# Eight-fold combine rows in the scratch of a four-layer mixture-of-experts kernel

## The chip, the cores and the metric

The kernel runs on the eight NeuronCores of one Trainium2 chip. Each core computes an eighth of the batch with the same program and the same weights; the cores exchange nothing. The metric is the device time of the slowest core in microseconds (us). Before the change it is 268.85 us, the median of three runs (268.83 to 269.45).

## The reference

`x` has shape (64, 64, 128), `ctx_768` (64, 64, 96). Four layers follow each other, each a gated cross-attention and a gated mixture of experts (a layer's two halves are added to `x`, scaled by a tanh of a gate). The change touches the experts of the first two layers, L0 and L1:

```
# L0: 32 experts of width 64, the best 6 of 4 of 8 groups, weights combine (T, 32), and one shared expert
def expert_step(acc, inp):
    gu, dn, c = inp
    g = xf @ gu[:I].T
    u = xf @ gu[I:].T
    o = jax.nn.silu(g) * u @ dn.T
    return (acc + c[:, None] * o, None)
# L1: 8 experts of width 256, the best 2, weights cw (T, 8), and a shared one
eo = jax.nn.silu(g) * u
moe_out = jnp.einsum('te,teh,ehd->td', cw, eo, w2)
```

Every token passes through every expert; the combine weight, zero for experts that are not chosen, scales the expert's hidden values (which is the same as scaling its output).

## The kernel before

A core has 8 sequences of 64 tokens, four tiles of 128 tokens. They are worked in two groups of two tiles, 256 tokens each. The phases are A0, F0, A1, F1, A2, F2, A3, F3: attention (A) and experts (F) of the layers L0 to L3, each for group 0 and group 1. Each compute engine runs an order that is written out by hand (`TENSOR_ORDER`, `SCALAR_ORDER`, `VECTOR_ORDER`, `POOL_ORDER`): a word such as `upF0.0` takes one step of that stage's program. Engines meet at semaphores alone, and an engine that waits in one step holds all steps behind it. In the order of TensorE the experts of one group lie between attention steps of the other.

In F0 a chunk is a pair of experts with 64 hidden values each, so that 128 partitions are full: 17 chunks, the first of them shared, 16 routed. In F1 a chunk is half an expert: 18 chunks, two shared. A chunk goes through these steps:

- TensorE, `experts_up_tensor`: gate and up matmuls into a PSUM bank (lines 1663 and 1664), in three banks by turns; it waits until the chunk that used the bank before has its product.
- ScalarE, `experts_scalar`: a tanh (line 1736). VectorE, `experts_vector`: two products (lines 1785 and 1792).
- POOL, `experts_pool`: the product with the combine row (line 1772), for routed chunks alone.
- TensorE, `experts_down_tensor`: four matmuls into the sum of all chunks (line 1689); it waits for the product of its chunk.

The combine rows reach line 1772 by way of the scratch in HBM. The routing's weights are turned to one row of 256 tokens for each expert, and VectorE copies them to `cw_rows` (line 1992). `spread_weights` on SP stores the rows (line 588), waits for the store (line 592), and reads them back into `V.c`, every row broadcast over the partitions that its expert has in the chunk (line 598). F0 has 32 rows: the upper and the lower 64 partitions of `V.c` have the even and the odd experts, 16 rows each. F1 has 8 rows, each over 128 partitions. `V.c` is 2 MB for F0 and 1 MB for F1, and one buffer serves all, so from the second spread on SP waits as well until the products of the spread before are made. Before the change F0's store is two DMAs of 16 KB; its reads are four pieces of four rows, each of two DMAs of 256 KB, one for each half of the partitions. F1 has one store of 8 KB and two reads of 512 KB. POOL waits for a piece where its first row is used (lines 1768 to 1770).

SP issues all DMAs, in one order (`sync_program`, lines 532 to 579): inputs and L0's experts; the spread of F0's group 0; L1's experts (`load_experts`, line 543, 3.5 MB); the spread of F0's group 1; the spread of F1's group 0; when F0's down matmuls have ended, L2's and L3's experts; the spread of F1's group 1; the output. A wait on SP holds every later DMA.

Of the kernel before, what the change touches and what calls it, by code (L numbers as in the profile page):

```python
# [7 lines left out]
F32 = mybir.dt.float32  # L8
# [8 lines left out]
P = 128  # L17
# [3 lines left out]
GROUPS = 2  # L21
TG = TILES // GROUPS
GC = TG * P
EPS = 1e-5
A0, F0, A1, F1, A2, F2, A3, F3 = PHASES = range(8)
# [10 lines left out]
EXPERTS = {F0: 32, F1: 8, F2: 8, F3: 4}  # L36
# [3 lines left out]
ROUTED = {p: CHUNKS[p] - SHARED[p] for p in CHUNKS}  # L40
SPREADS = {F0: 16, F1: 8, F2: 8}
PRODS = 14
SPREAD_PIECES = {F0: 4, F1: 2}
YCS, YSS = 4, 4
BATCHES = (0, 1), (1, 3), (3, 5), (5, 7), (7, 8)
HID3 = 256
# [178 lines left out]
def allocate(nc, ctx, A, out):  # L225
    K = Kernel()
    K.A, K.out = A, out

    def sb(name, shape, dt=F32):
        return ctx.enter_context(nc.sbuf_tensor(name, shape, dt))  # L230

    def signal(name, counts):
        return Signal(ctx.enter_context(nc.semaphore(name)), counts)

    def once(name):
        return ctx.enter_context(nc.semaphore(name))

    def per(n, *phases):
        return {p: n for p in phases}

    K.ln = {}
    for name, phases in (("attention", ATTENTION), ("expert", EXPERT)):
        L = Kernel()
        L.steps = signal(f"{name}_ln_steps", {p: LN_STEPS[p] for p in phases})
        each = per(1, *phases) | ({F3: TG} if F3 in phases else {})
# [10 lines left out]
        for p in phases:  # L256
# [37 lines left out]
    K.ys_made = signal("ys_made", {F2: ROUTED[F2] - 1})  # L294
    K.ycT_psum = signal("ycT_psum", {F2: len(BATCHES)})
    K.yc_made = signal("yc_made", {F2: len(BATCHES)})
    K.c_stored = signal("c_stored", {F0: 32, F1: 16})
    K.c_loaded = {p: [[once(f"c_loaded_{p}_{g}_{i}") for i in range(SPREAD_PIECES[p])] for g in range(GROUPS)]
                  for p in SPREAD_PIECES}
    K.down_done = signal("down_done", CHUNKS | {F3: N3})  # L300
    K.logits_psum = signal("logits_psum", per(1, *EXPERT))
# [81 lines left out]
    K.ys = [sb(f"ys_{i}", [P, TG, D]) for i in range(YSS)]  # L383
    K.forms = sb("forms", [P, E3 * D])
    K.cw_rows = sb("cw_rows", [32, GC])
    K.scratch = {p: nc.dram_tensor(f"c_scratch_{p}", (GROUPS, EXPERTS[p], GC), F32, kind="Internal").ap()
                 for p in SPREAD_PIECES}

    K.diag = sb("diag", [P, HP])
# [33 lines left out]
    x, c = K.w_x[:, :], K.w_c[:, :]  # L423
# [89 lines left out]
def half(x):  # L513
    return slice(SEQ * x, SEQ * (x + 1))


def tiles(g):
    return range(TG * g, TG * (g + 1))
# [6 lines left out]
def previous(p, g, among):  # L525

    order = [(q, h) for q in among for h in range(GROUPS)]
    i = order.index((p, g))
    return order[i - 1] if i else None


def sync_program(nc, sp, K):
    A = K.A

    def load(dst, name, sem):
        sp.dma_start(dst, A[name]).then_inc(sem, 16)

    def load_experts(p):

        J, n = CHUNKS[p], PIECES[p]  # L540
        for i in range(n):
            lo, hi = (x * J // n * 3 * P for x in (i, i + 1))
            sp.dma_start(K.raw[p][:, lo:hi], A[f"experts_{p}"][:, lo:hi]).then_inc(K.experts_loaded[p], 16)

    load(K.ctx[:, :, :], "ctx", K.ctx_loaded)
    load(K.X[:, :, :], "x", K.x_loaded)
    load(K.w_first_c[0:DC, :], "w_first_c", K.first_c_loaded)
    load(K.cols[:, :], "columns", K.columns_loaded)
    load(K.w_first[:, :], "w_first", K.first_loaded)
    sp.dma_start(K.rows[:, :], A["rows"].to_broadcast([P, N_ROWS])).then_inc(K.rows_loaded, 16)  # L550
    load(K.cT[A1][0:DC, :], "ctxT", K.ctxT_loaded)
    load(K.w_c[0:DC, :], "w_c", K.w_c_loaded)
    load(K.router[:, :], "router", K.router_loaded)
    load_experts(F0)
    load(K.w_x[:, :], "w_x", K.w_x_loaded)
    mask = A["mask"].rearrange("(t b) k -> b t k", b=2)
    for x in range(2):
        sp.dma_start(K.mask_words[half(x), :, :], mask[x:x + 1].to_broadcast([SEQ, TILES, SEQ // 4]))\
            .then_inc(K.mask_loaded, 16)
    spread_weights(nc, sp, K, F0, 0)  # L560
    sp.wait_ge(K.k3T_psum, 1)
    load_experts(F1)
    spread_weights(nc, sp, K, F0, 1)
    spread_weights(nc, sp, K, F1, 0)
    sp.wait_ge(K.down_done.sem, K.down_done.ended(F0, 1))
    load_experts(F2)
    load(K.w1, "experts_up_3", K.experts_loaded[F3])
    load(K.w2, "experts_down_3", K.experts_loaded[F3])
    spread_weights(nc, sp, K, F1, 1)

    out_v = K.out.rearrange("(t b) s d -> (b s) t d", b=2)
    done = K.ln[F3].x_done
    for g in range(GROUPS):
        for i, t in enumerate(tiles(g)):
            sp.wait_ge(done.sem, done.value(F3, g, i + 1))
            sp.dma_start(out_v[:, t, :], K.X[:, t, :]).then_inc(K.stored, 16)

    sp.wait_ge(K.mask_loaded, 32)
    sp.wait_ge(K.stored, 16 * TILES)


def spread_weights(nc, sp, K, p, g):

    V, E, n = K.v[p], EXPERTS[p], SPREAD_PIECES[p]
    sp.wait_ge(K.cwT_ready.sem, K.cwT_ready.value(p, g, 1))
    m = 2 if p == F0 else 1
    for x in range(m):
        sp.dma_start(K.scratch[p][g][x * E // m:(x + 1) * E // m, :], K.cw_rows[x:E:m, :]).then_inc(K.c_stored.sem, 16)
    before = previous(p, g, (F0, F1))
    if before:  # L590
        sp.wait_ge(K.hid_made.sem, K.hid_made.ended(*before))
    sp.wait_ge(K.c_stored.sem, K.c_stored.ended(p, g))
    rows, each = K.scratch[p][g], SPREADS[p] // n
    for i in range(n):
        for x in range(m):
            part = half(x) if m == 2 else slice(0, P)
            first = x * SPREADS[p] + i * each
            sp.dma_start(V.c[part, i * each:(i + 1) * each, :],
                         rows[first:first + each, :].unsqueeze(0).to_broadcast([P // m, each, GC]))\
                .then_inc(K.c_loaded[p][g][i], 16)  # L600


def x_ready(engine, K, p, g):
# [961 lines left out]
def expert_of(p, j):  # L1565

    r = j - SHARED[p]
    return r // 2 if p == F1 else r
# [12 lines left out]
def chunk_number(p, g, j):  # L1581

    return sum(CHUNKS[q] for q in CHUNKS for _ in range(GROUPS) if q < p) + g * CHUNKS[p] + j
# [170 lines left out]
def experts_pool(nc, pool, K, p, g):  # L1754
    V, SH = K.v[p], SHARED[p]
    for j in range(SH, CHUNKS[p]):
        r = expert_of(p, j)
        if p == F2:
            if r == 0:
                continue  # L1760
            yield
            if r == 1:
                pool.wait_ge(K.route_steps.sem, K.route_steps.ended(p, g))
            rows_scaled(pool, K, g, r).then_inc(K.ys_made.sem, 1)
            continue
        yield
        pool.wait_ge(K.prod_made.sem, K.prod_made.value(p, g, j + 1))
        piece, fresh = divmod(r, SPREADS[p] // SPREAD_PIECES[p])
        if fresh == 0 and (p == F0 or (j - SH) % 2 == 0):
            pool.wait_ge(K.c_loaded[p][g][piece], 32 if p == F0 else 16)  # L1770
        prod = V.prod[chunk_number(p, g, j) % PRODS]
        pool.tensor_tensor(prod, prod, V.c[:, r, :], ALU.mult).then_inc(K.hid_made.sem, 1)  # L1772

# [779 lines left out]
```

## Time and profile before

| | |
|---|---|
| median of three runs | 268.85 us |
| the profiled execution | 269.14 us |
| its span on the slowest core (core 3) | 267.4 us |
| TensorE matmul, busy | 243.1 us, 91% |
| VectorE, busy | 194.2 us, 73% |
| ScalarE, busy | 111.8 us, 42% |
| POOL, busy | 105.9 us, 40% |

The span is from the first to the last instruction of a core; the profiled execution took 1.74 us more than its longest span. Busy times are shares of one core's span and overlap each other. Waits are put down to the engine or DMA whose semaphore came last; the chain of waits is followed back from the last instruction. The granted clock is TensorE's, as a share of 2.4 GHz; the lower level, 1.2 GHz, is 0.50. Times of a DMA "to landing" count from the start of its issue to its semaphore.

### The profile page before, as it was taken

How to read it: one execution, taken by the hardware profiler on the slowest of the kernel's cores; microseconds unless marked ns; L12 is line 12 of the kernel's file. 1: busy time of each engine (PE TensorE's matmuls, PEld its weight loads, DVE VectorE, ACT ScalarE, POOL GpSimd, SP SyncE). 2: the span in 40 equal slices, each digit the busy share in tenths (PEclk: the TensorE clock that was granted, in tenths of full speed). 3: DMA queues.
4: the chain of work that ended last, by engine and by line, in shares of the span. 5: the costliest groups of instructions: out<-in, count | busy, mean ns of one | idle time of the engine just before them, and what ended most of it. 6: DMA issues, size and time to landing. Idle time of an engine off the chain costs nothing.

```text
span 267.4 us, 5593 instructions; the slowest of 8 cores (263.0 to 267.4 us)
## 1 busy us (share of the span) xinstructions
PE 243.1 (91%) x2000; PEld 197.0 (74%) x2000; DVE 194.2 (73%) x685; ACT 111.8 (42%) x259; POOL 105.9 (40%) x163
## 2 busy tenths in 40 slices
PE   7699999799989999999999999999989997876693
PEld 7337767689966998779987889878966784555583
DVE  4867599467889668996776978647577588756973
ACT  2377653432142613344323542244524641762272
POOL 2675303565153972047422546440026424222410
PEclk9999999869999999999999999999999999999888
DMA  7995002996009400086004000000000000000001
GB/s 157 235 369 164 4 0 61 245 319 230 1 5 215 101 2 1 29 297 257 2 1 161 0 2 0 4 0 2 2 0 1 0 4 0 0 2 1 1 12 29
DMA packets 6091, 19.51 MB, mean 73 GB/s; under 512 B 1600, under 2 KB 2544, under 8 KB 5680
## 3 DMA queue, kind: packets, MB, share of 16 engines
q1 hardware_dynamic: 6064, 19.16, 24.4%
q8 instruction: 16, 0.26, 0.4%
q14 instruction: 11, 0.09, 0.1%
HBM read 18.81 MB, written 0.34 MB: 72 GB/s over the span
## 4 chain that ended last, share of the span: by engine, by line
PE 72%; DVE 12%; issue 5%; DMA 4%; POOL 3%; ACT 2%; SPq 0%; POOLq 0%; DVEq 0%
PE ps L1663 14%; PE ps L1689 13%; PE ps L1664 12%; PE ps L891 3%; PE ps L882 3%; PE ps L731 3%; PE ps L2076 2%; PE ps L874 2%; DMA work<-c_scratch 2%; PE ps L2091 2%; PE ps L1104 1%; PE ps L1145 1%; PE ps L1064 1%; DMA ctx<-in_ctx 1%; PE ps L1075 1%
## 5 line engine op out<-in xcount | busy, mean ns | idle before, releaser
L1772 POOL TENSOR_TENSOR work<-work 128x256 f32<-128x256 f32 x64 | 45.4, 727 | 47.7 <-DMA work<-c_scratch 25.9
L1736 ACT ACTIVATE work<-ps 128x256 f32<-128x256 f32 x88 | 33.4, 383 | 65.6 <-PE ps L1664 65.2
L1689 PE MATMUL ps<-raw,work 128*128 128x128 f32 x352 | 48.4, 277 | 1.8 <-POOL work L1772 1.8
L1785 DVE SCALAR_TENSOR_TENSOR work<-work,ps 128x256 f32<-128x256 f32 x88 | 36.4, 414 | 18.3 <-ACT work L1736 17.3
L1689 PEld LDWEIGHTS ps<-raw,work 128*128 128x128 f32 x352 | 44.8, 192 | 5.0 <-POOL work L1772 2.2
L1663 PE MATMUL ps<-yT_expert,raw 128*128 128x256 f32 x144 | 45.6, 399 | 0.8 <-ACT vd L1305 0.6
L1664 PE MATMUL ps<-yT_expert,raw 128*128 128x256 f32 x144 | 43.6, 385 | 0.0
L1792 DVE SCALAR_TENSOR_TENSOR work<-work,ps 128x256 f32<-128x256 f32 x88 | 36.5, 415 | 1.7
L1664 PEld LDWEIGHTS ps<-yT_expert,raw 128*128 128x128 f32 x144 | 27.9, 194 | 4.0
L1663 PEld LDWEIGHTS ps<-yT_expert,raw 128*128 128x128 f32 x144 | 23.8, 194 | 5.3 <-DVE work L1792 1.8
L663 POOL TENSOR_TENSOR raw<-raw,minus_half 128x2 f32<-128x2 f32 (+3 forms) x13 | 10.8, 836 | 32.1 <-DVE raw L695 18.3
L854 POOL TENSOR_TENSOR attn<-kT,diag 128x512 f32<-128x512 f32 x16 | 16.3, 1043 | 9.6 <-PE ps L874 9.4
L663 POOL TENSOR_TENSOR attention_rstd<-attention_rstd,minus_half 128x2 f32<-128x2 f32 x8 | 5.6, 700 | 24.1 <-DVE attention_rstd L650 24.1
L663 POOL TENSOR_TENSOR expert_rstd<-expert_rstd,minus_half 128x2 f32<-128x2 f32 x6 | 4.2, 702 | 25.5 <-DVE expert_rstd L650 25.5
L997 DVE TENSOR_REDUCE attn<-ps 128x16 f32<-128x1024 f32 x8 | 9.8, 1222 | 3.0 <-PE ps L874 3.0
L954 ACT ACTIVATE attn<-ps 128x1024 f32<-128x1024 f32 x8 | 8.2, 1024 | 8.5 <-PE ps L882 8.5
L1750 POOL TENSOR_TENSOR ys<-expert_yt,cw 128x256 f32<-128x256 f32 x14 | 8.7, 644 | 6.3 <-DVE cw L1964 6.3
L2173 ACT ACTIVATE raw<-ps,cols 128x128 f32<-128x128 f32 (+1 forms) x24 | 10.8, 492 | 0.8 <-PE ps L2076 0.7
L2076 PE MATMUL ps<-raw 128*128 128x128 f32 (+1 forms) x48 | 10.3, 342 | 0.2 <-ACT raw L2162 0.2
L1663 PE MATMUL ps<-work,raw 128*128 128x256 f32 x32 | 10.2, 400 | 0.1
L891 PEld LDWEIGHTS ps<-vd_small,attn 128*64 128x64 f32 x256 | 8.9, 148 | 1.7 <-issue 0.7
L2091 PE MATMUL ps<-raw 128*128 128x128 f32 x64 | 9.8, 288 | 0.0
(252 smaller groups left out, 445.6 us busy)
## 6 DMA issues: line engine op xcount, KB each, us to landing
work<-c_scratch SPq DMA_DIRECT2D x16, 256.0 KB, 7.3
raw<-in_experts SPq DMA_DIRECT2D x3, 1152.0 KB, 14.4
raw<-in_experts SPq DMA_DIRECT2D x4, 768.0 KB, 10.5
work<-c_scratch SPq DMA_DIRECT2D x4, 512.0 KB, 5.5
raw<-in_experts SPq DMA_DIRECT2D x2, 960.0 KB, 13.3
w_x<-in_w_x SPq DMA_DIRECT2D x1, 896.0 KB, 17.2
w_c<-in_w_c SPq DMA_DIRECT2D x1, 576.0 KB, 9.5
raw<-in_experts_up SPq DMA_DIRECT2D x1, 512.0 KB, 10.9
```

What stands on the lines that cost most here:

```text
L663: pool.tensor_tensor(out, source, K.minus_half[:, 0:source.shape[1]], ALU.pow).then_inc(ready, 1)
L854: last = pool.tensor_tensor(V.kbd[i][:, y, :, :], K.kT[p][:, t, y, :].unsqueeze(1).to_broadcast([P, HP, SEQ]), K.diag[:, :].unsqueeze(2).t ...
L891: last = mm(bank[O_SMALL[i]][half(y), j * n:(j + 1) * n], V.pT[i][:, j, half(y)], K.vd[p][:, TG * g + i, y, j, :], start=True, stop=True)
L1663: mm(bank[:, 0:GC], weight(K, p, j, 0), moving, start=True, stop=True)
L1664: mm(bank[:, GC:2 * GC], weight(K, p, j, 1), moving, start=True, stop=True).then_inc(K.gu_psum.sem, 1)
L1689: last = nc.tensor.matmul(d_bank[:, i * P:(i + 1) * P], prod[:, i * P:(i + 1) * P], weight(K, p, j, 2), start=False, stop=j == J - 1 and i ...
L1736: act.activation(V.th[n % 3], K.bank[up_bank(p, g, j)][:, 0:GC], ACT.Tanh, scale=0.5).then_inc(K.th_ready.sem, 1)
L1772: pool.tensor_tensor(prod, prod, V.c[:, r, :], ALU.mult).then_inc(K.hid_made.sem, 1)
L1785: dve.scalar_tensor_tensor(out=V.gate[n % 2], in0=V.th[n % 3], scalar=1.0, in1=bank[:, 0:GC], op0=ALU.add, op1=ALU.mult).then_inc(K.gate_m ...
L1792: dve.scalar_tensor_tensor(out=V.prod[n % PRODS], in0=V.gate[n % 2], scalar=0.5, in1=bank[:, GC:2 * GC], op0=ALU.mult, op1=ALU.mult).then_ ...
L2076: mm(K.bank[UP3[g][n % len(UP3[g])][c]][:, 0:width], K.w1[:, e, c * P:(c + 1) * P], V.ysT[g][n % len(V.ysT[g])], start=True, stop=True).th ...
L2091: last = mm(out[:, i * D:(i + 1) * D], V.hid[g][(2 * n + c) % len(V.hid[g])][:, i * P:(i + 1) * P], K.w2[:, 2 * e + c, :], start=c == 0, s ...
```

## The change

F0's combine rows are stored eight times over, so that the scratch has 16 copies of 16 rows (8 copies with the even experts, 8 with the odd ones); the store is one DMA. A read covers 128 partitions: its source steps over the 16 copies outermost, and each copy serves 8 partitions. F0's pieces are rows 0 to 1, 2 to 3, 4 to 7, 8 to 11 and 12 to 15, one DMA each. F1 keeps one copy, and its pieces are rows 0 to 1, 2 to 3 and 4 to 7. SP waits for the last piece of the spread that was issued just before, ahead of L1's experts and ahead of L2's.

```diff
-SPREAD_PIECES = {F0: 4, F1: 2}
+COPIES = {F0: 16, F1: 1}
+SPREAD_PIECES = {F0: ((0, 2), (2, 4), (4, 8), (8, 12), (12, 16)), F1: ((0, 2), (2, 4), (4, 8))}
...
-    K.c_stored = signal("c_stored", {F0: 32, F1: 16})
+    K.c_stored = signal("c_stored", {F0: 16, F1: 16})
...
-    K.scratch = {p: nc.dram_tensor(f"c_scratch_{p}", (GROUPS, EXPERTS[p], GC), F32, kind="Internal").ap()
+    K.scratch = {p: nc.dram_tensor(f"c_scratch_{p}", (GROUPS, COPIES[p], SPREADS[p], GC), F32,
+                                  kind="Internal").ap()
                  for p in SPREAD_PIECES}
...
     spread_weights(nc, sp, K, F0, 0)
     sp.wait_ge(K.k3T_psum, 1)
+    sp.wait_ge(K.c_loaded[F0][0][-1], 16)
     load_experts(F1)
     spread_weights(nc, sp, K, F0, 1)
     spread_weights(nc, sp, K, F1, 0)
     sp.wait_ge(K.down_done.sem, K.down_done.ended(F0, 1))
+    sp.wait_ge(K.c_loaded[F1][0][-1], 16)
     load_experts(F2)
...
-    V, E, n = K.v[p], EXPERTS[p], SPREAD_PIECES[p]
+    V, E = K.v[p], EXPERTS[p]
     sp.wait_ge(K.cwT_ready.sem, K.cwT_ready.value(p, g, 1))
-    m = 2 if p == F0 else 1
-    for x in range(m):
-        sp.dma_start(K.scratch[p][g][x * E // m:(x + 1) * E // m, :], K.cw_rows[x:E:m, :]).then_inc(K.c_stored.sem, 16)
+    m = E // SPREADS[p]
+    copies = K.scratch[p][g].rearrange("(x c) r q -> x c r q", x=m)
+    sp.dma_start(copies.rearrange("x c r q -> r x c q"),
+                 K.cw_rows[0:E, :].unsqueeze(1).to_broadcast([E, COPIES[p] // m, GC])).then_inc(K.c_stored.sem, 16)
     before = previous(p, g, (F0, F1))
     if before:
         sp.wait_ge(K.hid_made.sem, K.hid_made.ended(*before))
     sp.wait_ge(K.c_stored.sem, K.c_stored.ended(p, g))
-    rows, each = K.scratch[p][g], SPREADS[p] // n
-    for i in range(n):
-        for x in range(m):
-            part = half(x) if m == 2 else slice(0, P)
-            first = x * SPREADS[p] + i * each
-            sp.dma_start(V.c[part, i * each:(i + 1) * each, :],
-                         rows[first:first + each, :].unsqueeze(0).to_broadcast([P // m, each, GC]))\
-                .then_inc(K.c_loaded[p][g][i], 16)
+    for i, (lo, hi) in enumerate(SPREAD_PIECES[p]):
+        sp.dma_start(V.c[:, lo:hi, :].rearrange("p r q -> p (r q)"),
+                     K.scratch[p][g][:, lo:hi, :].rearrange("x r q -> x (r q)").unsqueeze(1).to_broadcast([COPIES[p], P // COPIES[p], (hi - lo) * GC]))\
+            .then_inc(K.c_loaded[p][g][i], 16)
...
-        piece, fresh = divmod(r, SPREADS[p] // SPREAD_PIECES[p])
-        if fresh == 0 and (p == F0 or (j - SH) % 2 == 0):
-            pool.wait_ge(K.c_loaded[p][g][piece], 32 if p == F0 else 16)
+        starts = [lo for lo, _ in SPREAD_PIECES[p]]
+        if r in starts and (p == F0 or (j - SH) % 2 == 0):
+            pool.wait_ge(K.c_loaded[p][g][starts.index(r)], 16)
```

## Rows read from the trace of the kernel before

**Rows 1.** List of cores: span and mean granted clock of TensorE

```profile
core 0: 263.1 us, clock 0.991
core 1: 267.0 us, clock 0.979
...
core 3: 267.4 us, clock 0.978
...
core 5: 265.1 us, clock 0.980
...
core 7: 267.3 us, clock 0.974
```

**Rows 2.** List of waits, core 3: us in total, times, longest us

```profile
POOL work L1772 <- DMA work<-c_scratch: 25.9, 4, 9.7
...
PE ps L1689 <- POOL work L1772: 1.8, 1, 1.8
```

**Rows 3.** Chain of waits, core 3, 39 to 52 us: start us, us, what

```profile
40.28 0.55 SPq L588
...
40.87 1.81 DMA c_scratch<-cw_rows
...
43.21 6.14 DMA work<-c_scratch
...
49.49 0.73 POOL work L1772
```

**Rows 4.** TensorE's timeline from 48 us: cores 0, 1, 3, 5, 7 in turn

```profile
49.36 0.71 PE L1689 MATMUL ps<-raw,work 128*128 128x128 f32 x4 [1.09 <-POOL work L1772]
...
49.42 0.71 PE L1689 MATMUL ps<-raw,work 128*128 128x128 f32 x4 [1.24 <-POOL work L1772]
...
50.26 0.71 PE L1689 MATMUL ps<-raw,work 128*128 128x128 f32 x4 [1.81 <-POOL work L1772]
...
48.85 0.71 PE L1689 MATMUL ps<-raw,work 128*128 128x128 f32 x4 [0.75 <-POOL work L1772]
...
49.52 0.71 PE L1689 MATMUL ps<-raw,work 128*128 128x128 f32 x4 [1.21 <-POOL work L1772]
```

**Rows 5.** Windows: us, engines' busy times, clock, DMA, GB/s; cores 3, 1, 1, 5, 7, 7

```profile
50.00:58.00 8.00, 7.74 (x53) 6.79 (x54) 3.62 (x9) 1.41 (x2) 7.13 (x11) 0.57 1.03 276
...
50.00:56.00 6.00, 6.00 (x53) 5.28 (x52) 3.67 (x9) 1.61 (x3) 6.00 (x10) 0.72 1.01 240
196.00:202.00 6.00, 5.22 (x20) 3.52 (x21) 3.27 (x19) 1.99 (x6) 1.69 (x3) 0.72 0.00 0
...
222.00:232.00 10.00, 8.99 (x34) 6.28 (x34) 5.50 (x31) 5.37 (x15) 4.61 (x5) 0.66 0.00 0
...
50.00:56.00 6.00, 6.00 (x53) 5.25 (x52) 3.07 (x9) 1.62 (x3) 6.00 (x10) 0.72 1.03 256
224.00:234.00 10.00, 9.01 (x34) 6.26 (x34) 5.59 (x30) 5.54 (x15) 4.38 (x5) 0.66 0.00 0
```

**Rows 6.** Landings: reads issued at 42.70 and at 141.35 (core 3); output stores

```profile
DMA to landing us min/median/max: 4.5/4.5/4.5
...
DMA to landing us min/median/max: 4.0/4.0/4.0
...
out<-X SPq DMA_DIRECT2D x4, 64.0 KB, 1.6
```

**Rows 7.** Window of core 3 amid the second spread's reads, columns as in rows 5

```profile
82.00:84.00 2.00, 2.00 (x17) 1.15 (x16) 1.93 (x3) 0.77 (x2) 0.00 (x0) 1.00 1.06 244
```

**Rows 8.** SP's timeline, the chain, line 1772's durations and starts (core 3)

```profile
47.82 2.72 SPq L543 DMA_DIRECT2D raw<-in_experts  x3
...
75.93 1.13 SPq L588 DMA_DIRECT2D c_scratch<-cw_rows  x2
...
106.46 0.70 PE ps L1663 x2
...
L1772 POOL TENSOR_TENSOR work<-work x64: 717/726/772, 49.5 to 166.6; 128x256 f32<-128x256 f32 x64
```

More of the change, by code:

```diff
@@ L296, in allocate @@
     K.yc_made = signal("yc_made", {F2: len(BATCHES)})
-    K.c_stored = signal("c_stored", {F0: 32, F1: 16})
-    K.c_loaded = {p: [[once(f"c_loaded_{p}_{g}_{i}") for i in range(SPREAD_PIECES[p])] for g in range(GROUPS)]
+    K.c_stored = signal("c_stored", {F0: 16, F1: 16})
+    K.c_loaded = {p: [[once(f"c_loaded_{p}_{g}_{i}") for i in range(len(SPREAD_PIECES[p]))] for g in range(GROUPS)]
                   for p in SPREAD_PIECES}
```

## The prediction, made before the change was run

> **What bounds the kernel now.** I read the list of cores first. The slowest core sets the time, and there are two levels: core 0 ends at 263.1 us with a granted clock of 0.991, cores 1, 3 and 7 at 267.0 to 267.4 with 0.974 to 0.979, core 5 between them at 265.1 [rows 1]. So some cores lose four microseconds that others with the same program don't lose. The list of waits says where TensorE is held by this part of the kernel. POOL's combine product (line 1772) waited 25.9 us for the reads of the scratch, four times, but TensorE waited for that product once, 1.8 us [rows 2]. Three of the four read waits are therefore hidden already, and only one has a price.
>
> The chain of waits from 39 to 52 us shows which: the first spread, L0's first group. The store is issued at 40.28 and is down at 42.68; the piece of the reads that POOL needs is down at 43.21 + 6.14 = 49.35; the product takes 0.73 [rows 3]; TensorE's down matmul starts at 50.26. TensorE had run out of up chunks 1.81 us before, at 48.45 [rows 4]. The other cores stood still at the same place for 0.75 to 1.24 us [rows 4].
>
> That idle time is the smaller half of the price. After it core 3's granted clock was 0.57 on average from 50 to 58, with TensorE busy 7.74 of 8 us: most of the stretch ran at 1.2 GHz, not at 2.4 [rows 5]. The work lost is 0.43 x 7.74 = 3.3 us. Cores 1 and 7 show 0.72 over 6 us at the same place, 0.28 x 6.00 = 1.7 us each [rows 5]. Core 5, idle for 0.75, and core 0, idle for 1.09, ended without such a loss there. Three cores have a second fall later: core 1 at 196 to 202, core 5 at 222 to 232, core 7 at 224 to 234 [rows 5]. Those come from other idle times, which this change doesn't touch. Core 3 has 1.81 + 3.3 = 5.1 us here and core 0 has 1.09; the difference, 4.0, is nearly the 4.3 by which their spans differ, so what is lost here reaches the end.
>
> **The change, part by part.** *Store.* Two stores of 16 KB become one of 256 KB, each row written eight times. The old second store landed 1.81 us after its issue began [rows 3]. With one store that clock starts at 40.28 instead of 40.87, so 42.1 is the lower bound. The upper bound: the stores of the output, 64 KB, land in 1.6 us [rows 6]; four of them end to end are 6.4 us, or 46.7. I take the small store plus its 240 KB more at the 244 GB/s that the second group's reads show [rows 7]: 1.0 us, so 43.1, since this is one DMA over the same engines as they are. The store is thus 0.4 us later than the old pair, not earlier.
>
> *First reads.* POOL's first product now waits for rows 0 and 1 over 128 partitions, 256 KB, where it waited for two DMAs of 256 KB, one for each half of the partitions. The trace has no DMA of the new form. Upper bound: the first old half landed 4.5 us after issue [rows 6]. Nearest is L1's last spread, 512 KB over 128 partitions with nothing ahead of it: 4.0 us [rows 6]. Half the bytes at 244 GB/s would be 1.05 us less, 2.95, which is the lower bound. I take 4.0, because the pieces behind it share the engines. The first piece is then down at 47.1 (45.0 to 51.2), 2.25 us earlier than 49.35. TensorE's need is met if it lands by about 48.45 - 0.85 = 47.6, and every core's idle time, 1.81 at most, is shorter than 2.25. So I count the whole idle time and the first fall of the clock as gone.
>
> Whether sixteen separate addresses make the later pieces faster hardly enters: half the bytes in the first piece are enough. If the reads kept the old form's 4.5 us, the piece would land at 47.6, still just in time.
>
> *Later pieces.* POOL needs two rows per 1.45 us (0.726 us each [rows 8]); two rows are 256 KB, 1.05 us at 244 GB/s. The reads stay ahead. In L1 the store stays as it is (one copy), and the first piece shrinks from four rows to two: the read wait gets shorter, and TensorE doesn't wait there, so it is worth nothing.
>
> *SP's queue.* An L0 spread issues 6 DMAs in place of 10, an L1 spread 4 in place of 3; nobody but the first read waits for those issues. The new wait holds SP until the first group's last piece is down, some 53 us (2.1 MB at 244 GB/s from 43.1, and the 1.9 us that the first piece takes beyond its bytes), where L1's experts were issued from 47.82; they are needed first at 106.46 [rows 8]. Their 3.5 MB take 13 us at the 276 GB/s of [rows 5], so some 40 us of cover are left; without it, each microsecond would be on the path. The next entry in SP's queue behind them, the second group's store, comes at 75.93 [rows 8]. L2's experts wait in the same manner for L1's first spread; they serve work that comes after line 1772's last product at 166.6 [rows 8].
>
> *What is late next.* In 50 to 58 us VectorE was busy for 3.62 and ScalarE for 1.41 of 8 us: they followed TensorE. POOL was busy for 7.13 [rows 5], but with products that had queued during the wait, which now start 2.25 us earlier. I charge nothing for these.
>
> *Sum.* Core 3: 267.4 - 1.81 - 3.3 = 262.3. Core 0: 263.1 - 1.09 = 262.0. Core 1: 267.0 - 1.24 - 1.7 = 264.1. Core 7: 267.3 - 1.21 - 1.7 = 264.4. Core 5: 265.1 - 0.75 = 264.35. Three cores agree on 264.4, because each keeps its later fall of the clock. The profiled execution took 269.14 with a span of 267.4, 1.74 more, and the median of the runs is 268.85, 0.29 less than it. So 264.4 + 1.74 - 0.29 = 265.85: I forecast 265.8 us, 3.0 us or 1.1% faster.
>
> **The rivals.** *The later falls vanish as well.* Each core reaches 196 to 234 us one to five microseconds earlier, and core 0 passes those places at full clock. If all eight do, the largest span is 262.3, and the time 262.3 + 1.45 = 263.75. Against it: three of eight cores fell, and one is enough. 0.17.
>
> *Only part comes.* The first piece lands 1.4 us later than I say, at 48.5; core 3 keeps 0.9 us of idle time and its half clock: 262.3 + 0.9 + 3.3 + 1.45 = 268.0. For it: the store's landing is on the path and no row has its form. Against it: a margin of 0.5 us on core 3 and more on most others. 0.12, and where the delay is a little longer it counts as no change.
> The Trainium skill's HBM Reference, section Latency, gives 0.2 us for an access on average and 2 us at high load; if the store met the latter, 1.8 us more, an estimate by that page would have the piece at 48.9, core 3 idle for 1.3 and the time at 268.4. No row here shows a store under load.
>
> *Nothing comes.* The change doesn't do what it says: TensorE, no longer stopped at 48.45, stops a chunk later for another engine, and the clock falls there. POOL's 7.13 of 8 us is for it, VectorE's and ScalarE's idle time against. 268.85; 0.06.
>
> *Slower, by the store.* Its source lies on 32 partitions in pieces of 1 KB, and it goes to HBM. If it moves at the output stores' pace, 64 KB in 1.6 us, it is down at 46.7, the first piece at 50.7, the product at 51.5, and TensorE idles for 3.1 us in place of 1.81. Then 268.85 + 1.3 = 270.2. It decides from the point where store and first read together take more than 49.35 - 40.28 = 9.07 us, against 6.8 in my sum. For it: the only stores of more than 16 KB in the trace have that pace. Against it: their 1.6 us are mostly fixed, as the 16 KB store takes 1.81. 0.08.
> The Trainium skill's DMA: Bandwidth & Descriptors, section Anatomy of one DMA, says that the wait for the confirmed write "can cause a surprisingly long delay especially when the write target is HBM", which would be this rival.
>
> **How the numbers follow.** The forecast has 0.57, the rivals 0.17, 0.12, 0.06 and 0.08. A measurement of this kernel can tell about 0.3%, 0.8 us, from no change. Faster: 0.57 + 0.17 + 0.07 of the partial case = 0.81; no change: 0.05 + 0.06 = 0.11; slower 0.08. The range 263.2 to 268.1 takes in the forecast, the case without later falls and most of the partial one.
>
> **What would show it.** Right: the store down near 43 us and the first piece near 47; no wait of TensorE for line 1772 at 48; granted clock 1.00 from 48 to 60 on all cores; the cores' spans at 262 to 264.5, the larger ones with a clock fall between 190 and 235; L1's experts issued near 53 and nobody waiting for them. Wrong: a first piece after 48; TensorE idle behind the fourth up chunk by another engine's doing; a low clock at 50 to 56 without that idle time; spans that stay at 267 with an added fall later on.

## The result, and the profile after

The change makes the kernel 0.65% slower: 270.72 us against 268.97, medians of 20 runs each in the same comparison, ratio 1.0065 (95%: 1.0037 to 1.0092). I had forecast 265.8, faster by 1.1%; the measured time lies above the range. Medians here and in the table further on are over all runs; ratios, intervals and the times of single runs leave out executions in a slower state, which some kernels show now and then. The profiled execution of the changed kernel took 270.57 us, 1.43 more than that of before. In its code the lines below sit one or a few places further on: the product is L1773, the down matmul L1690, the store L592, the reads L599, L1's experts L545, and SP's new waits L564 and L569.

The list of cores comes first, as before [rows 1]:

```profile
core 2: 267.6 us, clock 0.978
...
core 4: 263.1 us, clock 0.991
core 5: 265.3 us, clock 0.992
...
core 7: 268.8 us, clock 0.978
```

Core 4 is as fast as the best cores of before. Core 7 is 5.7 us behind it, and core 5 is 2.2 behind at the same clock. The list of waits of core 7, to be held against [rows 2]:

```profile
POOL work L1773 <- DMA work<-c_scratch: 24.7, 5, 7.0
...
PE ps L1690 <- POOL work L1773: 3.4, 2, 2.2
```

POOL's wait for the reads has hardly changed, but TensorE now waits for the product twice, and the longest wait is 2.2 us where it was 1.8. The chain of core 7 from 39 to 53 us is the one of [rows 3] again:

```profile
40.15 3.15 DMA c_scratch<-cw_rows
...
43.31 6.30 DMA work<-c_scratch
...
49.75 0.73 POOL work L1773
...
50.53 0.71 PE ps L1690 x4
```

The store is down 3.15 us after its issue (I had 2.8). The first piece, half the bytes, took 6.30 us where I had 4.0. From the start of the store's issue to the piece that is 9.46 us, where core 3 of before needed 9.07. TensorE's timelines say how often it stood still for the product; the number in brackets is the idle time (core 4; core 5 twice; core 7 twice):

```profile
48.87 0.71 PE L1690 MATMUL ps<-raw,work 128*128 128x128 f32 x4 [0.78 <-POOL work L1773]
...
50.12 0.71 PE L1690 MATMUL ps<-raw,work 128*128 128x128 f32 x4 [2.14 <-POOL work L1773]
...
83.12 0.71 PE L1690 MATMUL ps<-raw,work 128*128 128x128 f32 x4 [1.01 <-POOL work L1773]
...
50.53 0.71 PE L1690 MATMUL ps<-raw,work 128*128 128x128 f32 x4 [2.20 <-POOL work L1773]
...
85.36 0.71 PE L1690 MATMUL ps<-raw,work 128*128 128x128 f32 x4 [1.23 <-POOL work L1773]
```

The second of each pair is the spread of L0's second group. TensorE didn't wait there before, on any core; now it does on cores 1, 2, 5 and 7, for 0.41 to 1.23 us. Two windows of core 7 give the clock (columns as in [rows 5]):

```profile
52.00:58.00 6.00, 6.00 (x48) 4.99 (x46) 4.32 (x11) 2.07 (x4) 5.36 (x8) 0.72 0.54 136
...
232.00:244.00 12.00, 9.86 (x73) 7.54 (x72) 4.91 (x20) 7.30 (x18) 3.54 (x4) 0.86 0.01 2
```

With these numbers the spans can be summed. Core 4 without its 0.78 us of idle time is 262.3. Core 5: 262.3 + 2.14 + 1.01 = 265.45 (listed 265.3). Core 7: 262.3 + 2.20 + 1.23 + 0.28 x 6.00 + 0.14 x 9.86 = 268.8 (listed 268.8). So on these cores the idle times reach the end one for one, and on core 7 the falls of the clock add 3.1 us more.

What SP did is as foreseen. On core 7 it waited for the last piece ahead of L1's experts, and issued them at 56:

```profile
SPq L564 <- DMA work<-c_scratch: 9.8, 1, 9.8
```

```profile
56.23 1.28 SPq L545 DMA_DIRECT2D raw<-in_experts  x3
```

So the question was why a read of half the bytes took longer than I had reckoned.

### The profile page after: what moved, and what is told of

Same layout as the page of the kernel before. It is cut to its first block, busy times and chain, and to the rows that moved or that the text cites. A ratio compares the mean times of both kernels' runs of the same rounds, so it can differ in the third digit from the quotient of the medians.

```text
span 268.8 us, 5593 instructions; the slowest of 8 cores (263.1 to 268.8 us)
## 1 busy us (share of the span) xinstructions
PE 243.3 (91%) x2000; PEld 196.7 (73%) x2000; DVE 194.4 (72%) x685; ACT 112.0 (42%) x259; POOL 106.0 (39%) x163
## 4 chain that ended last, share of the span: by engine, by line
PE 67%; DVE 13%; DMA 8%; issue 5%; POOL 3%; ACT 2%; POOLq 0%; DVEq 0%; SPq 0%
PE ps L1690 13%; PE ps L1664 12%; PE ps L1665 11%; DMA work<-c_scratch 5%; PE ps L892 3%; PE ps L2077 3%; PE ps L883 3%; PE ps L732 2%; DMA c_scratch<-cw_rows 2%; PE ps L2092 2%; PE ps L875 2%; PE ps L1105 1%; PE ps L1146 1%; PE ps L1065 1%; DMA ctx<-in_ctx 1%
## 5 line engine op out<-in xcount | busy, mean ns | idle before, releaser
L1773 POOL TENSOR_TENSOR work<-work 128x256 f32<-128x256 f32 x64 | 45.5, 728 | 48.1 <-DMA work<-c_scratch 24.7
L1690 PE MATMUL ps<-raw,work 128*128 128x128 f32 x352 | 48.4, 278 | 3.4 <-POOL work L1773 3.4
L1690 PEld LDWEIGHTS ps<-raw,work 128*128 128x128 f32 x352 | 44.7, 192 | 7.0 <-POOL work L1773 4.2
L1665 PEld LDWEIGHTS ps<-yT_expert,raw 128*128 128x128 f32 x144 | 27.6, 192 | 3.8
L1664 PEld LDWEIGHTS ps<-yT_expert,raw 128*128 128x128 f32 x144 | 23.5, 192 | 5.2 <-DVE work L1793 1.8
L955 ACT ACTIVATE attn<-ps 128x1024 f32<-128x1024 f32 x8 | 8.2, 1024 | 9.6 <-PE ps L883 9.6
L2077 PE MATMUL ps<-raw 128*128 128x128 f32 (+1 forms) x48 | 11.0, 360 | 0.1
L892 PEld LDWEIGHTS ps<-vd_small,attn 128*64 128x64 f32 x256 | 8.3, 140 | 1.7 <-issue 0.7
```

Source lines behind the costliest of these rows:

```text
L892: last = mm(bank[O_SMALL[i]][half(y), j * n:(j + 1) * n], V.pT[i][:, j, half(y)], K.vd[p][:, TG * g + i, y, j, :], start=True, stop=True)
L1664: mm(bank[:, 0:GC], weight(K, p, j, 0), moving, start=True, stop=True)
L1665: mm(bank[:, GC:2 * GC], weight(K, p, j, 1), moving, start=True, stop=True).then_inc(K.gu_psum.sem, 1)
L1690: last = nc.tensor.matmul(d_bank[:, i * P:(i + 1) * P], prod[:, i * P:(i + 1) * P], weight(K, p, j, 2), start=False, stop=j == J - 1 and i ...
L2077: mm(K.bank[UP3[g][n % len(UP3[g])][c]][:, 0:width], K.w1[:, e, c * P:(c + 1) * P], V.ysT[g][n % len(V.ysT[g])], start=True, stop=True).th ...
```

## The experiments

Two measures are used throughout, both from the timelines of SP and POOL: "store" is the time from the start of the store's issue to the start of the first read's issue, and "read" the time from there to the start of POOL's first product. Means are over the cores of one profiled execution; L0a and L0b are the spreads of L0's two groups. "Idle" counts the cores on which TensorE stood still for the product, at the first and at the second spread. Each ratio is to the kernel before in the same comparison, whose median was 268.86 to 269.43 us for the other rows, so times of two rows are not to be divided. "One run" stands where the time is that of a single execution, and no ratio was worked out.

| kernel | time, us | ratio to before (95%) | store, L0a | read, L0a | read, L0b | idle, cores |
|---|---|---|---|---|---|---|
| before | 268.97 | | 2.42 | 6.28 | 5.24 | 8, 0 |
| after | 270.72 | 1.0065 (1.0037 to 1.0092) | 3.15 | 5.68 | 5.23 | 8, 4 |
| pad17 | 266.7 | 0.9930 (0.9896 to 0.9965) | 3.15 | 3.32 | 3.47 | 0, 0 |
| same_copy | 271.68 | one run | 3.16 | 5.66 | 5.13 | 6, 3 |
| no_bulk_wait | 270.76 | 1.0074 (1.0040 to 1.0108) | 3.16 | 5.17 | 4.59 | 6, 2 |
| old_small_first | 267.73 | 0.9969 (0.9936 to 1.0002) | 2.41 | 5.07 | 4.73 | 4, 0 |
| big_store_old_reads | 269.76 | 1.0009 (0.9970 to 1.0047) | 3.15 | 5.26 | 5.86 | 8, 5 |
| pitch_16k256 | 269.15 | one run | 3.16 | 4.36 | 4.06 | 4, 0 |
| pitch_20k | 267.65 | one run | 3.16 | 3.90 | 3.98 | 2, 0 |
| pitch_32k | 275.34 | one run | 3.16 | 5.80 | 4.01 | 7, 1 |
| pad17_no_wait | 267.44 | 0.9961 (0.9931 to 0.9991) | 3.16 | 3.23 | 3.44 | 0, 0 |

The two measures give the idle time. In every kernel here, on every core that stands still, it is store plus read less 7.40 us (7.38 to 7.41) at the first spread, and less 8.76 (8.75 to 8.77) at the second; two cores that come 0.1 us above 7.40 show no wait. Core 7 of the changed kernel has 3.16 + 6.44 = 9.60 and stands still for 2.20; at the second spread it has 3.27 + 6.72 = 9.99 and stands still for 1.23. In the kernel before no core had more than 8.43 at the second spread, so the wait hidden there had a margin of 0.33 us.

Against the kernel before, the changed kernel's store is 0.73 us longer at the first spread and 0.72 at the second, while its reads give back 0.60 and 0.01 in the mean. So the sum grows by 0.13 and 0.71.

**pad17: the copies 17 KB apart instead of 16.** Sixteen rows of 1 KB make a copy of 16 KB, so the sixteen addresses that a read visits lie a power of two apart. One unused row behind each copy changes that and nothing else.

```diff
+PAD = {F0: 1, F1: 0}
...
-    K.scratch = {p: nc.dram_tensor(f"c_scratch_{p}", (GROUPS, COPIES[p], SPREADS[p], GC), F32,
+    K.scratch = {p: nc.dram_tensor(f"c_scratch_{p}", (GROUPS, COPIES[p], SPREADS[p] + PAD[p], GC), F32,
...
-    copies = K.scratch[p][g].rearrange("(x c) r q -> x c r q", x=m)
+    copies = K.scratch[p][g][:, 0:SPREADS[p], :].rearrange("(x c) r q -> x c r q", x=m)
```

> The changed kernel with one unused row behind each of the 16 copies of L0's rows, so that copies lie 17 KB apart and not 16 KB; the same bytes, packets and order. In the changed kernel the first piece of L0's first spread reached POOL 5.68 us after its issue on average over the eight cores (5.0 to 6.4), and that of the second spread 5.23 (3.9 to 6.7). Theory A, addresses 16 KB apart collide in HBM and starve some engines: both averages fall to about 4.0, the spread between the two cores of a pair goes, TensorE's idle time at 48 us goes from 0.8 to 2.2 us to under 0.3 on all cores, time about 265 to 267 us. Theory B, the reads are slow because 16 cores' worth of reads of single rows load the same HBM whatever the addresses: averages stay within 0.4 us of the changed kernel's, time within 0.3% of it. Theory C, the larger store ahead is still being digested: as B.

This shows what the distance of the copies cost the changed kernel. With the same store, the same bytes and the same waits, the read falls from 5.68 to 3.32 us and from 5.23 to 3.47, TensorE stands still for the product on no core, and the kernel is 0.7% faster than before. Theories B and C, by which the reads would have stayed slow, are out; theory A had the direction, and put the reads at 4.0. Core 7's first piece, SP's issue and POOL's product:

```profile
42.74 3.04 SPq L600 DMA_DIRECT2D work<-c_scratch  x5
```

```profile
45.90 0.73 POOL L1774 TENSOR_TENSOR work<-work 128x256 f32<-128x256 f32 x1 [3.56 <-DMA work<-c_scratch]
```

The clock still falls late on some cores; core 3 sets the end of this execution, with a clock of 0.968:

```profile
core 3: 267.4 us, clock 0.968
...
core 7: 262.9 us, clock 0.985
```

**same_copy: all of L0's reads from the first copy.**

```diff
-                     K.scratch[p][g][:, lo:hi, :].rearrange("x r q -> x (r q)")...
+                     K.scratch[p][g][0:1, lo:hi, :].rearrange("x r q -> x (r q)")...
```

> The changed kernel with the store of 16 copies as it is, but every read of an L0 spread taken from copy 0 alone (all 128 partitions get the even experts' rows, so the odd experts are weighted with the even ones' rows; nothing else differs). Same bytes, packets, partitions and order; only the 16 addresses become one. Theory A (16 separate addresses collide): the first piece reaches POOL about 4.0 us after issue in both spreads, as L1's reads of one copy do in the changed kernel (3.7 to 3.9). Theory B (load of the HBM whatever the address): 5.2 to 5.7 as in the changed kernel. Theory C (the store just ahead): 5.2 to 5.7 too.

One address for all 128 partitions took 5.66 and 5.13 us, sixteen addresses 16 KB apart 5.68 and 5.23. Copies at that distance are worth nothing: the reads behave as if there were one. Theory A had expected 4.0 us from one address, so sixteen separate addresses are not what collides: one address is as slow as sixteen at that distance. The 5.2 to 5.7 of theories B and C came true here, but pad17 rules both out as the reason.

**pitch_16k256, pitch_20k, pitch_32k: other distances.** The padding alone differs, by 64, 1024 and 4096 numbers of 4 bytes for each copy of 16 KB.

```diff
+PAD = {F0: 64, F1: 0}
...
-    K.scratch = {p: nc.dram_tensor(f"c_scratch_{p}", (GROUPS, COPIES[p], SPREADS[p], GC), F32,
+    K.scratch = {p: nc.dram_tensor(f"c_scratch_{p}", (GROUPS, COPIES[p], SPREADS[p] * GC + PAD[p]), F32,
...
```

> The changed kernel with copies 16 KB and 256 bytes apart. With 17 KB the first pieces came 3.3 and 3.5 us after their issue, with 16 KB 5.7 and 5.2, with one address for all 5.7 and 5.1. If any departure from 16 KB is enough, 3.3 to 3.6 us and no idle time of TensorE at 48 us; if sixteen reads must lie in separate kilobytes, 4.5 us or more, with idle time on some cores.

> The changed kernel with copies 20 KB apart. If the cure is that the pitch is no power of two, 3.3 to 3.6 us to the first piece and no idle time of TensorE at 48 us, as with 17 KB; if it is that the sixteen addresses differ in the bits below 4 KB, 5.0 us or more.

> The changed kernel with copies 32 KB apart, another power of two. If more room between the copies were the cure, 3.3 to 4.0 us to the first piece; if it is the power of two that collides, 5.0 us or more and idle time of TensorE at 48 us on most cores.

At 16, 32, 16.25, 20 and 17 KB the first read of L0a took 5.68, 5.80, 4.36, 3.90 and 3.32 us. The expectation for 32 KB came true at L0a; its mean of 4.01 at L0b has another reason, given below under the cores that collide. Those for 16.25 and 20 KB did not: neither reaches the 3.3 to 3.6 us of 17 KB, and TensorE still stands still on four and on two cores. Each of the three is one execution, and executions differ: the 16 KB form gave 5.68 in the changed kernel and 5.17 in no_bulk_wait, the 17 KB form 3.32 and 3.23. On each kernel's slowest core the profile page's table of issues has the median from issue to landing of all pieces of 256 KB, L0's and L1's; after, with 17 KB, with 32 KB:

```profile
work<-c_scratch SPq DMA_DIRECT2D x8, 256.0 KB, 5.4
```

```profile
work<-c_scratch SPq DMA_DIRECT2D x8, 256.0 KB, 4.0
```

```profile
work<-c_scratch SPq DMA_DIRECT2D x8, 256.0 KB, 5.6
```

The Trainium skill's DMA: Bandwidth & Descriptors, section Latency and other measured facts, has a rule of this kind: row pitches at large powers of two slow HBM copies, and a few KiB of padding restore the rate. The traces here agree in kind, at far smaller pitches: 16 KB is slow, and 1 KB more is enough. The Trainium skill calls the cause an inference there, and no run here shows it either.

**no_bulk_wait and pad17_no_wait: SP's two new waits taken away,** from the changed kernel and from pad17.

```diff
-    sp.wait_ge(K.c_loaded[F0][0][-1], 16)
...
-    sp.wait_ge(K.c_loaded[F1][0][-1], 16)
```

> The changed kernel without SP's two waits ahead of L1's and L2's experts. Prediction's view: the waits are covered, so the time stays within 0.3% of the changed kernel; the first pieces of L0's two spreads come as in the changed kernel (5.7 and 5.2 us after issue), and L1's first spread gets slower again, 5.6 us after issue in place of 3.9, with no wait of TensorE behind it. Rival: the waits cost time somewhere, and the time falls by 0.5% or more.

> The kernel of pad17 (copies 17 KB apart) without SP's two waits ahead of L1's and L2's experts. If these waits are covered, as predicted, and no_bulk_wait showed (1.0074 beside 1.0065), the time stays at 0.990 to 0.996 of the kernel before, with 3.2 to 3.7 us to the first piece in L0's spreads. If the waits protect later pieces, POOL waits for a piece behind the first and TensorE shows idle time between 50 and 56 us, and the time rises by 0.3% or more over pad17.

The times don't move: the ratios are 1.0074 against 1.0065, and 0.9961 against 0.9930 with overlapping intervals. The second wait may do something. Without it SP issues L2's experts right behind L1's reads, in pad17_no_wait at 107.0 to 109.0 us where pad17 has them at 111.5 to 114.5, and L1's first read takes 5.39 us for 4.63 (4.57 for 3.89 without the padding). That is one execution of each, and with the waits kept this read varies from 3.63 (same_copy) to 5.10 (pitch_20k). In these two kernels TensorE does not wait there, except on one core of pad17_no_wait for 0.76 us; old_small_first, which has no such wait either, stands still there on three cores for 0.30 to 0.58. The waits are neither the loss nor the gain.

**old_small_first: the kernel before, with the small pieces alone.** Two small stores and halves of the partitions stay; the pieces are the new ones.

```diff
-SPREAD_PIECES = {F0: 4, F1: 2}
+SPREAD_PIECES = {F0: ((0, 2), (2, 4), (4, 8), (8, 12), (12, 16)), F1: ((0, 2), (2, 4), (4, 8))}
...
-            first = x * SPREADS[p] + i * each
-            sp.dma_start(V.c[part, i * each:(i + 1) * each, :],
+            first = x * SPREADS[p] + lo
+            sp.dma_start(V.c[part, lo:hi, :],
```

> The kernel before with only the pieces changed: rows 0 to 1, 2 to 3, 4 to 7, 8 to 11, 12 to 15, each still two DMAs over 64 partitions from one stored copy; two small stores; no bulk waits. If half the bytes in the first piece are worth what the prediction said, the first piece comes 1.0 us or more earlier than the 6.28 us after issue of the kernel before (two DMAs of 128 KB in place of two of 256 KB), TensorE's idle time at 48 us falls from 0.8 to 1.8 us to 0 to 0.8, and the time falls by 0.5 to 1.5%. If the first piece is held up by a fixed delay or by the pieces behind it, it comes within 0.4 us of 6.28 and the time stays within 0.3%.

**big_store_old_reads: the same, with the store of eight copies.** The halves read copies 0 and 8.

```diff
-    for x in range(m):
-        sp.dma_start(K.scratch[p][g][x * E // m:(x + 1) * E // m, :], ...
+    sp.dma_start(copies.rearrange("x c r q -> r x c q"), ...
...
-                         rows[first:first + each, :].unsqueeze(0)...
+                         K.scratch[p][g][x * COPIES[p] // m, lo:hi, :].unsqueeze(0)...
```

> The kernel of old_small_first (small first piece, two DMAs over 64 partitions for each piece, no bulk waits) with the eight-fold store in place of the two small ones; the reads take copy 0 and copy 8. Only the store differs from old_small_first, which took 0.9969 of the kernel before (0.9936 to 1.0002). Theory S, the larger store is what the change loses by: the store takes 3.15 us in place of 2.42, the first pieces come 4.7 to 5.1 us after their issue as in old_small_first, TensorE's idle time at 48 us grows by 0.4 to 0.7 us, and the time rises to 1.002 to 1.007 of the kernel before. Theory R, the form of the reads is what it loses by: the time stays within 0.3% of old_small_first.

The small pieces alone take 1.2 and 0.5 us off the reads (6.28 to 5.07, 5.24 to 4.73) and 0.3% off the time, with an interval that just takes in no change; I had expected 0.5 to 1.5%, and idle times up to 0.8 us where four cores show 0.60 to 1.13. For the big store neither theory fits: the ratio of 1.0009 lies between the two, and the reads are slower than either had them. The big store puts 0.74 us on the path at each spread, and TensorE's second wait is back, on five cores. Store and read together, for L0a and L0b: before 8.70 and 7.70; small pieces 7.48 and 7.18; with the big store 8.41 and 9.05; after 8.83 and 8.41. The big store alone gives back three quarters of the small piece's gain at the first spread and more than all of it at the second; in the changed kernel it is gone at both. How much of the difference between small pieces and the changed kernel belongs to the store and how much to the form of the reads, the times don't separate: the interval of big_store_old_reads overlaps both neighbours'.

**one_of_pair: the changed kernel on four cores.**

```diff
-    r = run_bass_kernel_spmd(nc, maps, core_ids=list(range(CORES)))
+    r = run_bass_kernel_spmd(nc, maps[::2], core_ids=list(range(0, CORES, 2)))
...
```

> The changed kernel, launched on cores 0, 2, 4 and 6 alone (the other four eighths of the batch are left out; their output repeats the neighbour's). In the changed kernel the first piece of the second spread came 3.9 to 4.6 us after its issue on the core of a pair (0 and 1, 2 and 3, ...) that was ahead by 0.6 us or more, 6.0 to 6.7 on the one behind; in the first spread, with both cores of a pair within 0.3 us, 5.0 to 6.4 on all. Theory P, the two cores of a pair collide where their reads overlap: alone, every core has 3.5 to 4.0 us in both spreads and TensorE no idle time at 48 us. Theory Q, a core's own sixteen streams collide: 5.0 us or more in the first spread, as with all eight cores.

The reads of L0a took 5.15 to 6.13 us, as theory Q had it. But there are signs that the four cores were two whole pairs. The store of L1, 1.37 us on even and 1.46 on odd cores with eight, alternates here as well; this sign is weak, as single_before shows 1.38 and then 1.46 on one core. The other sign is in the starts: in every kept trace of eight cores, one core of each pair (0 and 1, 2 and 3, ...) has its first instruction 12 to 13 us after its first record, and the other waits longer, from 18 us to 8 ms, as if for its partner; here cores 0 and 1, and 2 and 3, do the same. So the run decides nothing about pairs; it shows that four cores are enough for the slow reads.

**single_after and single_before: each kernel on one core.**

```diff
-    r = run_bass_kernel_spmd(nc, maps, core_ids=list(range(CORES)))
+    r = run_bass_kernel_spmd(nc, maps[:1], core_ids=[0])
...
```

> The kernel after, launched on one core alone; the other seven eighths of the batch are left out. Theory (the two cores of a pair collide while both read the scratch): without a partner POOL's first product follows the first read's issue by 3.5 to 4.1 us in both of L0's spreads, as the earlier core of a pair had after an offset of 0.6 us and more (3.9 us) and as L1's reads had at offsets near 2 us (3.8 to 4.0); the store stays at 3.1 to 3.2 us. Rival (a core's own 16 streams, 16 KB apart, collide with each other, the partner adds little): 5.0 us or more in both spreads, and TensorE still idle at 48 us.

> The kernel before, launched on one core alone; the other seven eighths of the batch are left out. Theory (pair): the first two halves, 512 KB, reach POOL within 4.3 to 5.0 us of the first read's issue in L0's first spread, where eight cores took 6.28 us; store 2.4 us. Rival (own streams): 5.8 us or more. If both single kernels have no partner, the kernel after should be 0 to 0.7 us earlier at POOL's first product than the kernel before, store and read together.

Without other cores the changed kernel's reads take 3.76 and 3.81 us: the theory's 3.5 to 4.1, not the rival's 5.0, and so against theory Q. SP's issues of both spreads, then POOL's first products (the first one waited last for VectorE, so its read was down before that):

```profile
42.73 3.10 SPq L599 DMA_DIRECT2D work<-c_scratch  x5
...
73.37 3.09 SPq L599 DMA_DIRECT2D work<-c_scratch  x5
```

```profile
46.49 0.73 POOL L1773 TENSOR_TENSOR work<-work 128x256 f32<-128x256 f32 x1 [4.15 <-DVE work L1793]
```

```profile
77.18 1.42 POOL L1773 TENSOR_TENSOR work<-work 128x256 f32<-128x256 f32 x2 [3.00 <-DMA work<-c_scratch]
```

And TensorE's down matmul has no idle time ahead of it; after on eight cores, then on one:

```profile
L1690 PE MATMUL ps<-raw,work 128*128 128x128 f32 x352 | 48.4, 278 | 3.4 <-POOL work L1773 3.4
```

```profile
L1690 PE MATMUL ps<-raw,work 128*128 128x128 f32 x352 | 48.2, 277 | 0.0
```

The kernel before on one core needs 4.77 and 4.86 us for its first 512 KB, where eight cores took 6.28 and 5.24. Store and read together, the changed kernel is ahead by 0.27 and 0.36 us at POOL's first product when it runs alone, and behind by 0.13 and 0.71 when eight cores run. The time is 263.80 for the changed kernel alone and 267.06 for the one before alone, one run each; the latter's granted clock is 1.00 from 44 to 190 us and falls only later, so that difference isn't all the change's.

**Which cores collide.** Within one execution the two cores of a pair (0 and 1, 2 and 3, ...) start their reads at different offsets. Each core's timeline counts from its own first instruction, and no trace has a common clock; that the cores of a pair begin together rests on the starts told above. In the changed kernel's L0b the offsets are 0.60, 0.86, 1.10 and 2.28 us; the earlier core's read took 3.87, 3.88, 3.86 and 4.62, the later one's 6.31, 6.61, 6.00 and 6.72. At offsets up to 0.26, in L0a, both take 5.0 to 6.4. The widest case is cores 6 and 7; SP's issue and POOL's product, first of core 6, then of core 7:

```profile
75.58 3.09 SPq L599 DMA_DIRECT2D work<-c_scratch  x5
...
80.20 1.42 POOL L1773 TENSOR_TENSOR work<-work 128x256 f32<-128x256 f32 x2 [3.81 <-DMA work<-c_scratch]
...
77.86 3.58 SPq L599 DMA_DIRECT2D work<-c_scratch  x5
...
84.58 2.78 POOL L1773 TENSOR_TENSOR work<-work 128x256 f32<-128x256 f32 x4 [6.04 <-DMA work<-c_scratch]
```

The later core of each of these pairs had also been the slower one at L0a, so this alone doesn't tell a late core from a slow one. The other kernels do. At L0b of the changed kernel, same_copy, no_bulk_wait and pitch_32k together, the later core took 6.0 to 7.0 us in all eight pairs where it was 0.6 to 2.8 us behind, and 3.6 to 4.8 in all seven where it was 3.8 to 6.3 behind. Core 2 of pitch_32k was the slowest of all at L0a, with 7.68, and took 3.76 at L0b, 5.8 behind its partner. Three of pitch_32k's four pairs are more than 4 us apart there, hence its mean of 4.01.

With 17 KB offsets matter little: at 0.06 us the two cores took 3.43 and 3.65, and all eight 3.27 to 3.70. L1's reads, which have one copy in every kernel, repeat the pattern in pad17. Cores 4 and 5 start 0.12 us apart and take 6.13 and 6.24; cores 2 and 3 start 1.97 apart and take 3.93 and 3.99 (cores 4, 5, 2, 3 in turn):

```profile
106.27 1.79 SPq L600 DMA_DIRECT2D work<-c_scratch  x3
112.40 6.22 POOL L1774 TENSOR_TENSOR work<-work 128x256 f32<-128x256 f32 x9 [9.56 <-DMA work<-c_scratch]
...
106.39 1.76 SPq L600 DMA_DIRECT2D work<-c_scratch  x3
112.63 6.23 POOL L1774 TENSOR_TENSOR work<-work 128x256 f32<-128x256 f32 x9 [9.76 <-DMA work<-c_scratch]
...
105.59 1.79 SPq L600 DMA_DIRECT2D work<-c_scratch  x3
109.52 5.54 POOL L1774 TENSOR_TENSOR work<-work 128x256 f32<-128x256 f32 x8 [7.35 <-DMA work<-c_scratch]
...
107.56 1.76 SPq L600 DMA_DIRECT2D work<-c_scratch  x3
111.55 5.53 POOL L1774 TENSOR_TENSOR work<-work 128x256 f32<-128x256 f32 x8 [7.50 <-DMA work<-c_scratch]
```

The trace of before has such offsets too. The read whose landing was borrowed for the forecast [rows 6] is core 3's, issued long after that of its partner, core 2 (core 2, then core 3):

```profile
137.44 0.80 SPq L598 DMA_DIRECT2D work<-c_scratch  x2
...
141.35 0.80 SPq L598 DMA_DIRECT2D work<-c_scratch  x2
```

That other cores make the read slow is shown by the run on one core. That it is the other core of the pair rests on these offsets; no run is known to have had one core of each pair. The Trainium skill's HBM Reference, section Specifications, says that the two cores of a pair share one HBM's bandwidth, which fits; but bandwidth is not what ran out, since with 17 KB the same bytes of the same cores come in 3.3 us.

## Why the prediction was wrong

- **The bound now** was read rightly. One wait of TensorE for the product at 48 us, and the falls of the clock, separate the cores; the changed kernel's spans are sums of the same two things.
- **The store** was sized nearly right: 3.15 us for 2.8, inside the bounds, 0.73 later than before instead of 0.4. That is a third of a microsecond of my margin of 0.5 on core 3. This 0.73 was to be paid by the faster read.
- **The first read is the step that failed.** I put 4.0 us for 256 KB, from L1's last spread [rows 6], and called later addresses no matter: "half the bytes in the first piece are enough". Landing took 4.90 us on core 0 and 6.30 on core 7, and to the product all eight cores needed 5.03 to 6.44, 5.68 in the mean; the upper bound of 4.5 was too low as well. So the read gave back 0.60 us of the old 6.28, and not the store's 0.73. The row was core 3's, issued at 141.35 [rows 6]; its partner, core 2, had issued the same read at 137.44, 3.9 us earlier. In L0's first spread partners start within 0.26 us, and a read that visits one address, or addresses 16 KB apart, then takes 5.0 us and more. Without company the same read takes 3.76 (single_after), and with other addresses 3.32 (pad17). The trace of before would have said so: at L1's last spread cores 4 and 5 start 0.26 us apart and take 4.46 and 5.24 us, core 3 4.18 (to the product). I took size and form as what sets the time, and left out the company and the distance of the addresses.
- **The sixteen copies** I had taken to be of little weight. At 16 KB apart they weigh nothing (same_copy). At 17 KB store and read come to 6.47 and 6.63 us, where the small pieces alone have 7.48 and 7.18 and the kernel before 8.70 and 7.70: about half of the gain belongs to the copies, net of their longer store, and to the one-DMA form of the reads, which no run separates from them.
- **The idle time and the first fall of the clock** followed from that step: had the piece landed near 47, they would have gone, as pad17 shows on all eight cores (products from 45.90 to 47.61, granted clock 1.00 from 48 to 60). I missed as well that 0.71 us more for store and read at the second spread, all of it the store's, would make TensorE wait there, where the smallest margin before was 0.33. I had priced that spread at nothing, because three of four read waits were hidden, without asking by how much.
- **The slower rival** had the right point of decision, 9.07 us for store and first read together, which cores 5 and 7 passed. Its mechanism, a store of 6.4 us, is not what came: the store took 3.15. Measured against my sum, these cores passed the point by the read. Measured against their own values before, the store is 0.75 of the 0.98 us by which core 7 is later, and 0.74 of the 1.39 of core 5. So a longer store is part of the loss, though longer by 0.73 us and not by 4.0; that the rival's 270.2 lies near 270.72 is luck in part.
- **Right:** SP's waits are covered (no_bulk_wait equal). L1's experts were issued at 54.8 on core 0 and 56.2 on core 7 where I had 53; my sum had 1.9 us for what the first piece takes beyond its bytes, where its own figures, 4.0 less 1.05, give 2.95 and 54.6. And smaller pieces in L1 give nothing that can be seen; later falls of the clock stay. The last is also why pad17, with the whole idle time gone, comes to 266.7 and not to the 263.75 of the rival without later falls: with such a landing my 265.8 is 0.9 us off, and the gain 0.7% where I had 1.1%.

## What to carry to other kernels

When eight cores run one program in step, a DMA's duration must be taken from a stage where the cores are as close together as in the stage that it is to price; look at the partner core's timeline before a row is borrowed. Where the idle time is a sum less a constant, as here, that constant is the number to forecast against. For copies of data in HBM, made to spread reads, the distance decides: at 16 and 32 KB they gave nothing, at 16.25 and 20 KB a part, and at 17 KB one unused row turned a loss of 0.65% into a gain of 0.7%. And a wait that is hidden has a margin: a step that moves the same path by 0.7 us must be held against each of its hidden repeats, not only against the one that shows.

## What the runs showed of the hardware

- A broadcast read of 256 KB from one address in HBM took 3.9 to 4.0 us on two cores of a pair that started 2 us apart, and 6.1 to 6.2 on both of a pair that started 0.12 us apart (pad17, L1). In L0's longer spread of the changed kernel the later core still pays at 2.3 us: 6.7 against 4.6. Alone on the chip a core took 3.8.
- Sixteen addresses 16 or 32 KB apart acted like one where the cores of a pair start together (L0a: 5.68, 5.80 and 5.66 us); 16.25, 20 and 17 KB gave 4.36, 3.90 and 3.32. The reason is open.
- A store of 256 KB in pieces of 1 KB from 32 partitions was down 3.15 us after its issue began, the pair of 16 KB stores 2.42: eight times the bytes for 0.73 us. It was 3.15 to 3.23 us on average in every kernel with this store, while the reads varied by microseconds.
- Idle time of TensorE does not always cost clock: core 5 stood still for 2.14 us and kept 1.00 afterwards; core 7 stood still for 2.20 and showed 0.72 from 52 to 58 us. What decides between the two is open.
